# A decoder layer in four phases: one program in place of four blocks, with a new order of the work

**Profile.** The page is one execution under the profiler, slowest core; times in us unless marked ns, Lnnn a source line. Parts: engine busy times, 40 slices in busy tenths (PEclk is TensorE's granted clock), DMA queues, the critical chain, the costliest instruction groups (busy, mean ns, idle before and its releaser), DMA issues. The chain is left out here.

```text
span 475.8 us, 5895 instructions; the slowest of 8 cores (467.0 to 475.8 us)
## 1 busy us (share of the span) xinstructions
PE 391.8 (82%) x1997; PEld 310.4 (65%) x1997; DVE 237.7 (50%) x549; ACT 231.7 (49%) x465; POOL 153.0 (32%) x135
## 2 busy tenths in 40 slices
PE   7689999597898998556529998996899975569997
PEld 5356678465456676445428996895898875456775
DVE  2776456345545666313033453338234463338995
ACT  2355566245377776206434465356364634236552
POOL 1356557334535544103300023003110134245550
PEclk9989999989799999978759999999899989688999
DMA  8935263010252200054952255121540036059940
GB/s 227 278 110 191 82 215 87 2 43 0 64 194 85 61 0 3 0 131 115 237 127 67 65 144 135 46 67 47 147 152 2 1 111 218 24 142 330 343 167 10
DMA packets 20732, 53.20 MB, mean 112 GB/s; under 512 B 2800, under 2 KB 7872, under 8 KB 20448
## 3 DMA queue, kind: packets, MB, share of 16 engines
q1 hardware_dynamic: 20704, 52.84, 37.8%
HBM read 52.62 MB, written 0.21 MB: 111 GB/s over the span
## 5 line engine op out<-in xcount | busy, mean ns | idle before, releaser
L1249 DVE CUSTOM_DVE_ANT_0 c_P<-c_scores,inv_dev 128x1500 f32<-128x1500 f32 x14 | 24.1, 1720 | 71.1 <-PE c_scores L1319 41.8
L196 DVE TENSOR_REDUCE kss<-sq 125x4 f32<-125x512 f32 x48 | 32.9, 685 | 35.8 <-ACT sq L170 35.5
L170 ACT ACTIVATE sq<-p_keys 125x512 f32<-125x512 f32 x48 | 28.8, 599 | 39.7 <-PE p_keys L209 38.7
L1319 PE MATMUL c_scores<-cT_hi,q_hi 128*128 128x500 f32 x84 | 35.9, 428 | 4.8 <-DVE c_mx L1249 3.6
L177 POOL TENSOR_TENSOR cT_lo<-stageT,cT_hi 128x500 fp32r<-128x500 f32 x12 | 15.5, 1298 | 74.0 <-ACT cT_hi L163 74.0
L1221 POOL TENSOR_TENSOR c_c_lo<-sq,c_c_hi 125x768 fp32r<-125x768 f32 x8 | 14.7, 1839 | 72.5 <-ACT c_c_hi L1141 72.5
L188 POOL TENSOR_TENSOR krs<-kss,mhalf 125x16 f32<-125x16 f32 x12 | 36.0, 2997 | 1.0
L1147 ACT ACTIVATE c_P<-c_P,c_ebias 128x1500 f32<-128x1500 f32 x14 | 21.7, 1547 | 28.3 <-DVE c_ebias L1255 28.3
L1319 PE MATMUL c_scores<-cT_hi,q_lo 128*128 128x500 f32 x84 | 35.4, 421 | 0.0
L1319 PE MATMUL c_scores<-cT_lo,q_hi 128*128 128x500 f32 x84 | 34.9, 415 | 0.0
L1341 PE MATMUL p_keys<-PT_hi,c_c_hi 125*128 125x256 f32 (+1 forms) x72 | 24.4, 339 | 9.5 <-DVE PT_lo L1268 9.5
(11 more groups left out here) (297 smaller groups left out, 1088.2 us busy)
## 6 DMA issues: line engine op xcount, KB each, us to landing
w<-w_dram SPq DMA_DIRECT2D x24, 512.0 KB, 5.8
stageT<-ctxT_dram SPq DMA_DIRECT2D x18, 250.0 KB, 4.8
d_w<-w_dram SPq DMA_DIRECT2D x16, 256.0 KB, 13.5
d_w_raw<-w_dram SPq DMA_DIRECT2D x8, 512.0 KB, 12.6
stageT<-proj_w_dram SPq DMA_DIRECT2D x12, 256.0 KB, 3.3
sq<-ctx_dram SPq DMA_DIRECT2D x8, 375.0 KB
inv_dev<-deviation_rows SPq DMA_DIRECT2D x4, 656.2 KB, 5.1
inv_dev<-deviation_rows SPq DMA_DIRECT2D x4, 562.5 KB, 7.1
```

What stands on the lines that cost most here:

```text
L170: act.activation(k.sq[u % 4], k.p_keys[u % 2][0:TT_C], ACT.Square, scale=float(D) ** -0.5).then_inc(k.k_squared, 1)
L196: dve.tensor_reduce(out, k.sq[u % 4], AX_X, ALU.add).then_inc(k.k_summed, 1)
L1249: dve.tensor_tensor_reduce(P[i % 2][:].rearrange("p (a t) -> p a t", a=3), scores, inv_dev[i % 2].rearrange("p (a t) -> p a t", a=3), 1.0, ...
L1319: ins = pe.matmul(scores[:, t, :], x[:, kc, b, m * QR:(m + 1) * QR], c[:, kc, :], start=n == 0, stop=n == len(terms) - 1)
```

**Old kernel.**

| | before |
|---|---|
| time, median of 3 | 481.05 us (480.67 to 482.94) |
| profiled execution, its time | 477.62 us |
| its span on the slowest core (core 2) | 475.8 us |
| spans of the 8 cores | 467.0 to 475.8 us |
| TensorE matmul busy | 391.8 us, 82%, 1997 instructions |
| VectorE busy | 237.7 us, 50% |
| ScalarE busy | 231.7 us, 49% |
| GpSimd busy | 153.0 us, 32% |
| read from HBM | 52.62 MB, 111 GB/s over the span |

**Reference program.**

```python
x = x + attn(_layernorm(x))           # 16 heads of 128, rotary, causal mask
x = x + xattn(_layernorm(x), ctx)     # fp8-rounded inputs and projections
x = x + ffn(_layernorm(x))            # 16 experts, the best 4 by a gate

# xattn: attention over x itself, and attention of the same rows over the 1500 context rows
kx, vx = jnp.split(jnp.einsum('bsi,oi->bso', cond, w_kv_x), 2, axis=-1)
kx = _ln(kx.reshape(b, sc, g, d), kxln_w, kxln_b)      # needs a deviation for each context row and group
xout = _gqa(qx, kx, vx).reshape(b, s, nh * d)
cat = jnp.concatenate([core, xout], axis=-1)
catq = _div_clamp_fp8(cat, proj_smooth)
return jnp.einsum('bsi,oi->bso', catq, wproj) * (proj_in_scale * proj_w_scale)
```

**Change tried.** One block holds the programs of all phases one behind the other, so that engines pass from phase to phase at their own waits. PSUM becomes one tensor of eight banks, and a few semaphores carry on counting across phases. The identity matmuls are gone. The steps of the context phase are sorted by given times too, and those of all phases have new times: 24 key units now lie in the attention phase and 24 in the cross phase (20 and 28 before). The first two pairs' deviation rows have places of their own and are loaded in the cross phase; pairs 1 and 3 score into a second buffer. Three layer norms take both powers in one GpSimd instruction. Key weights are centred and split in halves. SyncE's loads are sorted by times as well, and expert weights are loaded once the last mixture is done.

```diff
-WARM = 20
+KEY_STAGES = 3
+Phase = namedtuple("Phase", "sync scalar gpsimd vector tensor")
...
+    def load_deviations(self, sp, i):
+        k = self.k
+        b, m = divmod(i, NM)
+        if m == 0:
+            sp.wait_ge(k.rows_stored[b], 16)
+        row = 0
+        while row < QR:
+            g, at = divmod(QR * m + row, QN)
+            n = min(QN - at, QR - row)
+            sp.dma_start(k.inv_dev(i)[row:row + n, :], k.d_rows[b * G + g:b * G + g + 1, :].to_broadcast([n, SC])).then_inc(k.dev_loaded[i % 2], 16)
+            row += n
...
-A_UNITS, A_UNIT_0, A_UNIT_STEP = 20, 4.0, 0.75
+A_UNIT_PARTS = ((14, 0.69, 12.12), (10, 12.4, 16.17))
...
-                        for _ in range(WARM // 2):
-                            pe.matmul(k.tp[:, 0, :], k.ident[:], k.ident[:, 0:T2], start=True, stop=True)
...
-    nc.clear_and_free_semaphores(own)
-    nc.all_engine_barrier()
+        return Phase(sync, scalar, gpsimd, vector, tensor)
...
-X_EARLY = 12
-X_UNIT_TIMES = [-11.5 + 0.8 * i for i in range(X_EARLY)] + [0.3 + 1.1 * i for i in range(NU - A_UNITS - X_EARLY)]
+X_UNIT_PARTS = ((4, -11.44, -1.7), (20, -1.66, 10.46))
+X_DEVIATION_LOADS = (-12.04, -10.88)
+X_ROWS_AT = (-NX, 5 * NX)
...
+                if step == "deviations":
+                    sp.wait_ge(k.attended, NQUAD)
+                    keys.load_deviations(sp, n)
...
+C_SCORE = (-0.15, -0.04, 0.03)
+C_TURN = (0.94, 1.07, 1.28)
+C_CHUNK_LAGS = {"soft": 0.13, "exp": 0.64, "sum": 0.52}
+C_LATE = (0.62, 0.6, 0.23)
+C_MIX = (2.4, 2.31, 1.21, 1.41, 1.39, 1.91)
+C_GROUP_LAGS = {"mixture": 1.62, "out": 2.49, "quantise": 2.33}
+C_SPLIT = ((4, 13.55, 14.8), (10, 15.12, 16.39), (2, 18.26, 18.58))
+C_DEVIATION_LEAD = 2.58
...
+        def scores(i):
+            first = 0 if i in (1, 3) else 3
+            return k.banks[:, first:first + 3, 0:SC // 3]
...
-                    wait(pe, weighted, i)
+                if t == 0:
+                    wait(pe, weighted, i - 1 if i in (1, 2, 3) else i)
...
-                    wait(sp, weighted, i - 1)
+                wait(sp, weighted, i - 1 if i >= 4 else 0)
...
-                    if s == ROUNDS - 2:
-                        for e in range(EARLY):
-                            w1_upper(act, k, e)
-                        mixture(MIX_ROUNDS[s][0])
+                if step == "mixture":
+                    mixture(n)
+                if step == "p_hi":
+                    projection_hi(n)
...
-                sp.wait_ge(b_zeroed, 1)
-                for row in (0, LO_ROW):
-                    sp.dma_start(b_raw[row:row + E, :], k.d_b1).then_inc(b_loaded, 16)
-                load_w1(sp, k, EARLY)
+            sp.wait_ge(k.mixed, MIX_STEPS * len(GROUPS))
+            load_w1(sp, k, EARLY)
+            load_w1(sp, k, EARLY + 1)
+            sp.wait_ge(k.out_done, len(GROUPS))
...
-                for _ in range(3 * WARM // 4):
-                    pe.matmul(idle_at, k.ident[:], k.ident[:], start=True, stop=True)
-                pe.wait_ge(normed, 1)
+            pe.wait_ge(normed, 3)
...
+        in_spare = [k.spare[1][:, j * size:j * size + SC] for j in range(2)]
+        k.inv_dev = lambda i: in_spare[i] if i < 2 else in_wk[i % 2][:]
...
+        phases += [expert_phase(nc, k)]
+        with nc.Block() as block:
+            @block.tensor
+            def _(pe):
+                for phase in phases:
+                    phase.tensor(pe)
```

More of the change, by code:

```diff
@@ L1 @@
+from collections import namedtuple
 from contextlib import ExitStack
@@ new lines, with spread @@
+A_UNIT_LAGS = {"k_project": -0.03, "k_square": 0.81, "k_sums": 2.52}
+A_UNIT_PARTS = ((14, 0.69, 12.12), (10, 12.4, 16.17))
+A_POWER_LAG = 4.96
+A_CONTEXT = {"key_centre": (-5.22, -0.67), "key_hi": (-1.0, 1.09), "key_lo": (-1.69, 1.94)}
+A_SCALES = 6.4
+A_PART_LAGS = {"ctx_hi": -2.65, "ctx_lo": 0.1}
+A_TURN_KEYS = {"keys_turn": 5.77, "keys_turn_read": 6.1}
+A_WEIGHT_LEAD = 3.51
+A_OUT_LOADS = (-2.86, 5.04, 11.93, 12.59)
+A_PART_LOADS = (1.23, 1.85, 4.51, 8.8, 9.24, 11.75)
+def spread(*parts):
+    return [first + (last - first) * i / count for count, first, last in parts for i in range(count)]
@@ L321, in attention_order, with attention_loads @@
         steps += [(c + lag, name, j) for name, lag in A_HEAD_LAGS.items()] if kind == "k" else []
-    steps += unit_steps(0, [A_UNIT_0 + A_UNIT_STEP * u for u in range(A_UNITS)], A_UNIT_LAGS, A_POWER_LAG)
+    steps += unit_steps(0, times, A_UNIT_LAGS, A_POWER_LAG)
     return in_order(steps)
+def attention_loads():
+    steps = [(c - A_WEIGHT_LEAD, "weights", c) for c in range(NW, NA + NW)]
+    steps += [(time, "context", KEY_STAGES + n) for n, time in enumerate(A_PART_LOADS)]
+    return in_order(steps + [(time, "out", j) for j, time in enumerate(A_OUT_LOADS)])
 def attention_phase(nc, k):
@@ L647, with sync @@
-X_UNIT_LAGS = {"k_project": 0.0, "k_square": 0.5, "k_sums": 0.7}
-X_EARLY = 12
-X_UNIT_TIMES = [-11.5 + 0.8 * i for i in range(X_EARLY)] + [0.3 + 1.1 * i for i in range(NU - A_UNITS - X_EARLY)]
-X_POWER_LAG = 1.0
-X_PART_LAGS = {"ctx_hi": -1.9, "ctx_lo": -1.8}
-X_PARTS, X_PART_LOADS = 10, {5: (10,), 7: (11,)}
-X_TURN = -7.6
+        def sync(sp):
+            sp.dma_start(k.x[:], k.d_x).then_inc(x_loaded, 16)
+            load_weights(sp, k, 0)
+            sp.wait_ge(b_zeroed, 1)
+            for row in (0, LO_ROW):
+                sp.dma_start(b_raw[row:row + NA, :], k.d_attn_b).then_inc(b_loaded, 16)
+            sp.dma_start(wk_half(wk_raw, 0), wk_half(k.d_ctx_wk, 0)).then_inc(wk_loaded[0], 16)
+            keys.load(sp, 0)
+            load_weights(sp, k, 1)
+            sp.dma_start(k.tables[:], k.d_tables).then_inc(tables_loaded, 16)
+            sp.dma_start(wk_half(wk_raw, 1), wk_half(k.d_ctx_wk, 1)).then_inc(wk_loaded[1], 16)
+            keys.load(sp, 1)
+            load_weights(sp, k, 2)
+            sp.dma_start(k.vec[:], k.d_vec).then_inc(loaded, 16)
+            load_weights(sp, k, 3)
+            keys.load(sp, 2)
+            sp.dma_start(bo[:], k.d_bo.to_broadcast([T2, C])).then_inc(loaded, 16)
+            for step, n in attention_loads():
+                if step == "weights":
+                    load_weights(sp, k, n)
+                if step == "context":
+                    keys.load(sp, n)
+                if step == "out":
+                    wait(sp, summed, n - 1)
+                    sp.dma_start(wo[n % 2], k.d_attn_wo[:, HC * n:HC * (n + 1), :]).then_inc(wo_loaded[n % 2], 16)
@@ L980 @@
 MIX_STEPS = NT_C // MIX_STEP
[L981 to L998 removed]
+SECOND = NM
@@ new lines, with context_order @@
+C_AGAIN = (5.84, 6.3, 6.32, 6.49, 6.74, 6.76)
+C_AGAIN_LAGS = {"again_hi": 0.0, "again_lo": 0.05}
+C_SPLIT = ((4, 13.55, 14.8), (10, 15.12, 16.39), (2, 18.26, 18.58))
+C_SPLIT_LAGS = {"p_hi": 0.0, "p_lo": 0.05}
+C_PROJECT = ((5, 15.99, 17.61), (11, 17.72, 18.37))
+C_DEVIATION_LEAD = 2.58
+C_WV = 3.25
+C_CONTEXT_LOADS = (-0.04, -0.04, 0.44, 2.0, 3.42, 3.85, 9.53, 10.27)
+C_AGAIN_LOADS = (0.51, 0.8, 0.92, 0.93, 0.94, 2.55)
+C_PROJECT_LOADS = ((6, 9.33, 12.34), (10, 14.86, 17.34))
+def context_order():
+    steps = []
+    for i in range(NCHUNK):
+        at = i + (C_LATE[i] if i < len(C_LATE) else 0.0)
+        steps += [(i + lag, "score", (i, t)) for t, lag in enumerate(C_SCORE)]
+        steps += [(at + lag, name, i) for name, lag in C_CHUNK_LAGS.items()]
+        steps += [(at + lag, name, (i, r)) for name, lags in (("scale", C_SCALE), ("turn", C_TURN), ("hi", C_HI), ("lo", C_LO)) for r, lag in enumerate(lags)]
+    for n, group in enumerate(GROUPS):
+        steps += [(group[-1] + C_MIX[n] + C_MIX_PACE * step, "mix", (n, step)) for step in range(MIX_STEPS)]
+        steps += [(group[-1] + C_MIX[n] + lag, name, n) for name, lag in C_GROUP_LAGS.items()]
+    for times, lags in ((C_CONTEXT, C_CONTEXT_LAGS), (C_AGAIN, C_AGAIN_LAGS), (spread(*C_SPLIT), C_SPLIT_LAGS), (spread(*C_PROJECT), {"project": 0.0})):
+        steps += [(time + lag, name, n) for name, lag in lags.items() for n, time in enumerate(times)]
+    return in_order(steps)
@@ L999, in context_phase, with context_loads @@
+def context_loads():
+    steps = [(i - C_DEVIATION_LEAD, "deviations", i) for i in range(2, NCHUNK)] + [(C_WV, "values", 0)]
+    for name, times in (("context", C_CONTEXT_LOADS), ("again", C_AGAIN_LOADS), ("projection", spread(*C_PROJECT_LOADS))):
+        steps += [(time, name, n) for n, time in enumerate(times)]
+    return in_order(steps)
+def context_phase(nc, k):
+    order = context_order()
+    NPW = ND
     keys = KeyUnits(k)
@@ L1054, in p_lo @@
             return split_at[1][c % NPS]
-        def there(i):
-            return 0 <= i < NCHUNK
         def slot_free(i):
@@ new lines, in again_lo, with projection_lo, sync, load_C @@
+        def again_lo(eng, j):
+            at = slice(j * KT_D, (j + 1) * KT_D)
+            eng.wait_ge(again_hi_done, j + 1)
+            eng.tensor_tensor(k.cT_main[1][:, :, at], again[j], k.cT_main[0][:, :, at].bitcast(F32), ALU.subtract).then_inc(again_lo_done[j % 2], 1)
```

(147 more changed lines are left out.)

1913 lines of the change are left out of this document (875 added, 1038 removed).

**Forecast.** TensorE, busy 392 of 476 us, sets the pace, so its idle stretches are the gain: context start 20, last mixture 7, expert start 9, attention and cross 7, together 43 us; 481 - 43 = 438 us, range 424 to 458.

**After the run.** The kernel now needs 11.9% less time.

The kernel after took 425.7 us (median of 4 runs, 422.29 to 435.28), the kernel before 480.86 us in the same comparison (4 runs, 477.44 to 482.94). The ratio is 0.8807, with a 95% interval of 0.8714 to 0.8901: 55 to 57 us less, where 43 were forecast. Some executions ran slower because a part of the cores was granted a lower clock, so differences between runs go by the ratios and by the other executions (422.29 and 424.15 us of the kernel after); in the two experiments that put the key units back most cores had 0.81 of TensorE's clock through the mixtures each time, and these two go by the cores that had not and by starts ahead of that stretch.

A forecast was written before the change was run, and what follows sets the result against it.

The forecast's parts named there:

- Attention and cross: First two phases: finer interleaving and one barrier less save 7 us, the least certain term; TensorE already busy 37.4 of 40.
- The start of the context phase: Context phase's pipeline fill, 200 to 240 us: first rows loaded during cross and a second score buffer save 20 us.
- The last mixture: One 9.0 us wait for the mixture ScalarE copies after ten weight splits; putting it among the splits saves 7 us.
- The expert start: Stretch 400 to 440 us, behind the barrier: loads issued before the projection ends bring the experts' VectorE loop forward, 9 us.
- The rival: In-order lists and shared load queue: 24 weight chunks losing 2 us each eat the gain, 486 us; slower: 0.05.

**Why the kernel became faster, and by more than forecast.**

The main cause is the new order of the work, each engine of which goes through its list in order: above all the new places of the key units (the projections, squares and sums of context rows that yield the deviation rows), then the new order of steps in the context phase, and only in a smaller part the missing barriers. With the key units alone put back to their old places (with their loads and stores), the first score of the context phase came 24 to 28 us later, and the cores at the usual clock ended at 434.7 to 442.7 us in place of 409.5 to 420.5. With the context phase's steps alone put back into the old rounds (and its loads fitted to them), the kernel took 444.8 us, about 20 us more than the change. With the four blocks and barriers alone put back it took 434.2 us, 10 to 12 us more; some 8 of these come from a bias load that the new order of loads puts behind eight others and that a barrier then holds back, while the kernel before, with the same barrier, issued it first. With the first deviation rows alone loaded late it took 426.7 us, 3 to 5 us more. These parts add up to a little more than the 55 to 57 us of the whole; presumably they lean on each other.

The forecast was 438 us, with a range of 424 to 458; 425.7 us were measured, at its low end, and the ratio of 0.8807 makes 423.6 of the 481.05 us that the forecast started from. The direction was right, and so was the way of reading: TensorE's idle stretches are the price. Two terms failed, one was missing, one was right and one too large:

- **Attention and cross, 7 us forecast: 21.1 measured, the step that failed most.** The forecast took one stretch, 140 to 180 us with TensorE busy 37.4 of 40 us, for the whole of two phases. Some 5 of the 21 us are the missing barriers (with them alone put back the first score comes 5.2 us later), the rest is order. The same trace had 14.75 of 20 us busy in 80 to 100, 15.90 in 100 to 120 and 15.59 in 180 to 200. The mechanism is filler work: the key units depend on little, and the change moves them into earlier gaps. Before, they ran from 28 to 198 us and were still running when nothing else was left to do, and behind the last one stood a chain of square, sums, power and turn: TensorE waited 4.9 us for the power alone. After, they run from 15 to 162 us, TensorE is busy 60.00 of 60 us in 20 to 80 and 40.00 of 40 in 120 to 160, and the chain ends long before its result is needed. With the units put back alone, the stretch from the start of cross to the first score went from 86.3 to 102.4 us; TensorE was busy 84.1 us in it (81.4 with the change) and stood still 18.4 (4.9).
- **The mixtures, not in the sum: 15.0 measured.** The forecast has no term for this stretch and gives no reason for leaving it out. TensorE was busy 129 of 142 us in it, but four times a round asked for a mixture before VectorE had made the residues for it, 9.5 us of idle time, and the old rounds alone brought this back (9.7 us of such waits and 142.0 us for the stretch, where the change has 126.8). The remainder of the 15 us is spread over smaller waits and over fewer busy us (128.8 before, 125.4 after, with some matmuls less in the stretch); it was not taken apart further.
- **The start of the context phase, 20 us forecast: 12.3 measured.** The forecast held that a single score buffer and late deviation rows make each pair wait. The wait for the rows was there: VectorE stood 29.3 us for them before, around the fill, and no longer does. So the mechanism was right and the size too large. Taking this wait away laid bare the next one: ScalarE splits context rows ahead of the first exp, and waits 12.7 us for their load. Its buffers were free from 173.9 us on, but SyncE issued it at 186.3, behind the store of the deviation rows in its list and a wait for the last residue of the queries (184.2). With the first rows alone late again the fill grew by only 2.6 us. Of the 12.3 us, 7.3 stayed when the old rounds were put back with their loads fitted; 5.0 are the order of steps. The second score buffer was not taken out alone. The first exp had its input at 191.8 us and began at 198.3, behind a split of other data that stood ahead of it in ScalarE's list and whose load was late. The Trainium skill, "Trainium Architecture — The Big Picture", section "Inside one NeuronCore", says that each engine has an instruction stream of its own and that engines synchronise only through semaphores. The trace agrees: TensorE and VectorE were done with this exp's input, and ScalarE's own stream held it.
- **The last mixture, 7 us forecast: right.** From the last mixture product to the products that take the mixture up it was 13.4 us and is 4.6 (medians of the cores), of which the projections behind them give 1.3 back: 7.5 us. The wait itself fell from 9.0 to 4.1 us on the slowest cores.
- **The expert start, 9 us forecast: 0.6 measured, the other step that failed.** The forecast took the weight load that lands at 442.8 us for what opens the experts' loop. But this loop had begun at 434.7. From the last projection to its first turn it was 17.8 us and is 17.2, and the loop itself stayed as it was (38.8 and 37.9 us), as forecast. The weight load left the chain of waits, a bias load of 6.6 us took its place, and the time hardly changed. The whole tail, from the last mixture product to the end, fell from 78.8 to 70.6 us, nearly all of it the last mixture. With the barriers alone put back it was 79.1 us, but not because the barriers had cost this much before: the new order of loads then brought the bias load late.
- **The rival, a step put too early in the one list that blocks ready work, 486 us,** did not come about as a whole, but its mechanism is in the trace: the split ahead of the exp is such a step.
- **The identity matmuls** were not put back alone. In the traces the first projection starts at 7.59 us with them and 7.52 without, and the experts' first products run some 0.9 us slower without; by these traces their removal moved next to nothing. The layer norms in one GpSimd instruction and the centred key weights were not put back alone either.

What stays open: why most cores were granted only 0.81 of the clock in the mixtures of the two kernels with old key-unit places, and how the 25 us that these places cost there, 4 more than the 21 gained up to the first score, divide between the old places and loads that no longer fit them.

**What to carry to other kernels.**

Where engines go through their lists in order, look for the work that depends on little and ask where it lies: here it belonged into the gaps of the early stages, not at the end with a chain of four engines behind it. Read the slack of a phase from all of its stretches, between the same events in both kernels, and not from one window that happens to be full. A removed wait is worth only its distance to the next wait on the same path, so look up what else is loading at that time before you count it. A long load in the chain of waits has a price only if the work behind it had not already begun: look at when that work starts. And a barrier put back tests the barrier only if the order around it still fits one.

**What was not expected of the hardware.**

A small part of the gain is TensorE's clock. In the fill of the context phase nearly the same matmuls (103 and 105) took 27.9 us of busy time before, at a granted clock of 0.75, and 24.4 after, at 0.85: 3.5 us less. In the kernel after, TensorE stood still from 193.5 to 200.9 us of the fill, and the matmuls behind this ran at 0.50, which is 1.2 GHz, before the clock came back to 1.00 (2.4 GHz, in 205 to 211 us):

```profile
193.50:200.90 7.40, 0.04 (x1) 0.00 (x0) 0.16 (x1) 3.09 (x5) 1.81 (x1) 0.77 0.46 123
200.90:204.00 3.10, 3.06 (x11) 2.86 (x12) 1.18 (x2) 2.28 (x4) 0.00 (x0) 0.50 0.55 116
```

The Trainium skill, "TensorE: Matmul & The Clock Gate", Part 1, section "What's actually happening", says that the throttled clock is the default and that activity releases it; the trace agrees in the fill. So a shorter gap paid twice there, once as idle time and once in the matmuls behind it.

A clock between 0.5 and 1.0 is not always a stretch spent at both, as it was put ahead of the forecast. With the key units at their old places, six stretches of 2 us between 250 and 352 us on core 7, in the mixtures, show 0.81 each, with TensorE busy throughout, so 0.81 was held and not mixed. Score matmuls then start 257 ns apart, 226 ns at 1.00 in the kernel after (medians):

```profile
270.00:272.00 2.00, 2.00 (x14) 1.89 (x14) 1.11 (x3) 1.08 (x3) 1.16 (x1) 0.81 0.00 0
```

The longest DMA link of a chain says little of what its removal brings: the weight load of 14.5 us went, and the stretch from the last projection to the first turn of the experts' loop became 0.6 us shorter.
